# State-space steps on 8 channels x 16 states, causal masks in 32-row tiles, bias rows in bf16, and a new order of turns

### Which function is being tuned?

```python
def _L3_attn_ref(hidden_states, in_proj_w, conv_w, ...):
    x, z = jnp.split(hidden_states @ in_proj_w.T, 2, axis=-1)   # 256 channels each
    ...                                                         # 4-tap causal convolution
    x = jax.nn.silu(xc)
    dt_r, Bm, Cm = jnp.split(x_dbl, [H_DT, H_DT + H_DS], axis=-1)   # 16 + 16 + 16 per head
    delta = jax.nn.softplus(delta + dt_proj_b.reshape(N_HEADS, H_DIN))
    def step(s, inp):                                           # state: 64 channels x 16 per head
        dA = jnp.exp(d_t[..., None] * A)
        s = s * dA + (d_t * u_t)[..., None] * B_t[:, :, None, :]
        return (s, jnp.einsum('bhdn,bhn->bhd', s, C_t))
    _, ys = lax.scan(step, s0, scan_in)
    ...
def _L1_attn_ref(hidden_states, w_attn, b_attn, w_proj, b_proj):
    ...
    w = jnp.where(mask > 0, w, NEG)                             # mask: lower triangle
    w = jax.nn.softmax(w, axis=-1)
    ...
    return attn @ w_proj.T + b_proj
...
    x = x + _L3_attn_ref(_layernorm(x, axis=-1), ...)
```

### What was edited?

In the state-space section a step now holds 8 channels x 16 states on the partitions, for two such sets of 8 channels side by side. B and C are brought to all partitions once for each section (`s_rep`, copied from PSUM to SBUF by ScalarE), and what is spread out in each pair of steps is delta and delta x u, by fp32 matmuls of 32 rows that stand in the four row groups of TensorE. The products with C are added over states by `sel_sum`, whose four matmuls write 32 partitions each. The three-part rows and their arithmetic are gone. A causal mask is added by four bf16 matmuls of 32 x 32 per bank, which leave out the columns on the side where the mask is zero. Bias rows are split into three bf16 rows at the start of the program. The strings of turns are replaced; TensorE's has 1,448 "w" for 1,193 in the loop's body (run three times) and 1,370 for 1,308 at the end. The order on VectorE changes too: the product for the next step stands between a scan and the product behind it, and one signal from TensorE stands for two steps' sums.

```diff
-    c["causal"] = np.where(i >= j, 0.0, -1e9).astype(np.float32)
-    c["causal_T"] = np.where(i <= j, 0.0, -1e9).astype(np.float32)
+    q32 = (p % 32)[:, None, None] + 32 * np.arange(4)[None, :, None]
+    c["causal"] = np.where(q32 >= np.arange(L), 0.0, -1e9).astype(np.float32).reshape(128, 4 * L)
+    c["causal_T"] = np.where(q32 <= np.arange(L), 0.0, -1e9).astype(np.float32).reshape(128, 4 * L)
...
-    row = np.arange(96)[:, None, None]
-    c["sel_state"] = ((row % DS == np.arange(DS)[None, :, None]) &
-                      (row % 32 // DS == np.arange(128)[None, None, :] // 64)).astype(np.float32)
+    k4 = np.arange(4)[None, :, None]
+    c["sel_channel"] = (p[:, None, None] % 32 == 8 * k4 + np.arange(128)[None, None, :] // DS).astype(np.float32)
+    c["sel_sum"] = (8 * k4 + p[:, None, None] // DS == np.arange(32)[None, None, :]).astype(np.float32)
...
-                    def bias_row(pe, t, row, start=True):
-                        w = row.shape[-1]
-                        pe.matmul(t[:, 0:G * w].rearrange("p (s f) -> p s f", s=G), ones_row[:],
-                                  spread(row, G), start=start, stop=False, skip_group_check=True)
+                    def bias_row(pe, t, name):
+                        k = BIASES.index(name)
+                        pe.matmul(row_tiles(t), ones_row_bf[:], spread(bias_bf[:, k * D:(k + 1) * D], G), start=True,
+                                  stop=False, skip_group_check=True)
...
-                        def masking(pe, t, turned, s):
+                        def masking(pe, t, turned, s, j):
                             v = row_tiles(t)
                             last = None
                             if mask == "causal":
-                                last = pe.matmul(v, ident_bf[:], spread((causal_T_bf if turned else causal_bf)[:], NI),
-                                                 start=False, stop=True, skip_group_check=True)
+                                r = slice(32 * j, 32 * j + 32)
+                                for c in range(4):
+                                    part, cols = slice(32 * c, 32 * c + 32), slice(0, 32 * c + 32) if turned else slice(32 * c, L)
+                                    last = pe.matmul(v[part, :, cols], ident32_bf[r, :],
...
+                                                     spread((causal_T_bf if turned else causal_bf)[r, c, cols], NI),
+                                                     start=False, stop=True, skip_group_check=True)
...
+                            yield
+                            pe.wait_ge(ev(nm + ".xc"), 2 + before(nm + ".xc"))
+                            t = P.open(pe, nm + ".dtr")
...
-                            for k, c in pairs:
-                                yield
...
-                                                  start=True, stop=True), f"{nm}.rows{k}{c}")
+                                last = pe.matmul(t[quads[c], :], W["s_x"][:, c * 32:c * 32 + 32], xc[:, c, :], start=True,
+                                                 stop=True, skip_group_check=True)
+                            P.close(last, nm + ".dtr")
+                            def widened(c):
+                                yield
+                                t = [P.open(pe, f"{nm}.wide{2 * c + h}", width=2 * N) for h in range(2)]
+                                for m in range(2):
+                                    for h in range(2):
+                                        r = slice(64 * h, 64 * h + 64)
+                                        w = W["s_rep"][r, (2 * c + m) * 128:(2 * c + m + 1) * 128]
+                                        ins = pe.matmul(t[h][:, m * N:(m + 1) * N], w, xc[r, c, :], start=True, stop=True,
+                                                        skip_group_check=True)
+                                        if m == 1:
+                                            P.close(ins, f"{nm}.wide{2 * c + h}")
+                            yield from widened(0)
+                            yield
+                            P.wait_given(pe, nm + ".dtr")
+                            t = [P.open(pe, f"{nm}.dt{c}") for c in range(2)]
...
+                                P.close(pe.matmul(t[c], W["s_dt"][quads[c], :], dtr[quads[c], :], start=True, stop=True,
+                                                  skip_group_check=True), f"{nm}.dt{c}")
+                            yield from widened(1)
+                            yield
                             total = P.open(pe, nm + ".sum", hold=True, width=2 * N)
...
-                            def add_up(k):
...
+                            def spread_out(c, k):
+                                names = [f"{nm}.{x}.{c}.{k}.{half}" for half in range(2) for x in ("d", "u")]
+                                t = [P.open(pe, n, width=2 * N) for n in names]
+                                for turn in range(2):
+                                    for a in range(4):
+                                        x = (a + turn) % 2
+                                        src = delta if x == 0 else du
+                                        ins = pe.matmul(t[2 * (a // 2) + x][:, a % 2 * N:(a % 2 + 1) * N],
+                                                        W["sel_channel"][quads[a], k, :], src[quads[a], c, :], start=True,
+                                                        stop=True, skip_group_check=True)
+                                        if turn == 1:
+                                            P.close(ins, names[2 * (a // 2) + x])
+                                    if turn == 0:
+                                        ins.then_inc(ev(nm + ".half"), 1)
+                                        yield
+                                        pe.wait_ge(ev(nm + ".half"), 4 * c + k + 1 + before(nm + ".half"))
+                            def add_up(c, k):
+                                if k == 0:
                                     pe.matmul(total[:, c * N:(c + 1) * N], skip_diag[:, c, :], xc[:, c, :], start=True, stop=False,
                                               skip_group_check=True)
-                                P.wait_given(pe, f"{nm}.bc2.{c}.{n}")
-                                for j in range(2):
-                                    last = pe.matmul(total[:, c * N:(c + 1) * N], ident[:], yc[:, k % RING, j, :], start=False,
-                                                     stop=n == DS - 2 and j == 1, skip_group_check=True)
-                                if k < len(steps) - 1:
+                                pe.wait_ge(ev(nm + ".yc"), 8 * c + 2 * k + 2 + before(nm + ".yc"))
+                                for a in range(4):
+                                    last = pe.matmul(total[quads[a], c * N:(c + 1) * N], W["sel_sum"][:, k, :],
+                                                     yc[:, a // 2, a % 2, :], start=False, stop=k == 3, skip_group_check=True)
+                                if (c, k) != (1, 3):
                                     last.then_inc(ev(f"{u}.sum"), 1)
                                 else:
                                     P.close(last, nm + ".sum")
...
-                                    pe.wait_ge(ev(nm + ".parts"), 1 + before(nm + ".parts"))
-                                for m in (1, 2):
+                            pairs = [(c, k) for c in range(2) for k in range(4)]
+                            for n, pair in enumerate(pairs):
+                                yield
+                                if n == 0:
+                                    pe.wait_ge(ev(nm + ".start"), 1 + before(nm + ".start"))
+                                yield from spread_out(*pair)
+                                if n >= 1:
                                     yield
-                                    t = P.open(pe, f"{nm}.bc{m}.{c}.{n}", width=2 * N)
-                                    for j in range(2):
-                                        last = pe.matmul(t[:, j * N:(j + 1) * N], sel_state[:, n + j, :],
-                                                         parts[0:96, m - 1, c, :], start=True, stop=True,
-                                                         skip_group_check=True)
-                                    P.close(last, f"{nm}.bc{m}.{c}.{n}")
-                                if k >= 1:
-                                    yield
-                                    add_up(k - 1)
-                            yield
-                            add_up(len(steps) - 1)
+                                    add_up(*pairs[n - 1])
+                            yield
+                            add_up(*pairs[-1])
...
-                            for k, c in pairs:
...
-                            act.wait_ge(ev(nm + ".high"), 4 + before(nm + ".high"))
-                            for k, c in pairs:
-                                P.wait_given(act, f"{nm}.rows{k}{c}")
-                            act.copy(parts[32:64], rest[32:64])
```

(95 more changed lines are left out.)

286 lines of the change are left out of this document (134 added, 152 removed).

### What does the profiler show before the change?

The page is one execution under the profiler, slowest core; times in us unless marked ns, Lnnn a source line. Parts: engine busy times, 40 slices in busy tenths (PEclk is TensorE's granted clock), DMA queues, the critical chain, the costliest instruction groups (busy, mean ns, idle before and its releaser), DMA issues. The chain is left out here.

```text
span 4099.9 us, 100990 instructions
## 1 busy us (share of the span) xinstructions
PE 3809.7 (93%) x41447; PEld 2740.3 (67%) x41447; DVE 3002.7 (73%) x7740; ACT 1911.3 (47%) x4424; POOL 640.6 (16%) x924
## 2 busy tenths in 40 slices
PE   4899989999999989999989998999999999999987
PEld 3576666676666676676767666676766667666765
DVE  5668777686877868778776877868787687876762
ACT  2355444545336453464435644355543645335441
POOL 2110212111120121202111020210212012120003
PEclk6899989999999989999899998999999999999998
DMA  3300000000000000000000000000000000000012
GB/s 96 80 2 1 10 1 10 1 5 6 5 7 1 9 2 9 2 2 9 2 10 2 1 10 1 10 2 1 10 1 10 1 9 2 7 2 1 4 37 69
DMA packets 52824, 46.00 MB, mean 11 GB/s; under 512 B 8354, under 2 KB 48914, under 8 KB 52126
## 3 DMA queue, kind: packets, MB, share of 16 engines
q1 hardware_dynamic: 48076, 32.94, 3.0%
q0 software_dynamic: 2560, 5.79, 0.4%
q10 hardware_dynamic: 1714, 0.63, 0.1%
HBM read 27.25 MB, written 12.62 MB: 10 GB/s over the span
## 5 line engine op out<-in xcount | busy, mean ns | idle before, releaser
L2560 PE MATMUL banks<-ident_bf 128*128 128x256 bf16 x4887 | 699.3, 284 | 56.0 <-issue 21.7
L2560 PEld LDWEIGHTS banks<-ident_bf 128*128 128x128 bf16 x4887 | 486.5, 103 | 196.1 <-issue 58.4
L1014 DVE TENSOR_REDUCE scratch<-banks 128x4 f32<-128x512 f32 x512 | 324.0, 684 | 91.0 <-PE banks L838 37.8
L865 PE MATMUL banks<-scratch 32*128 32x512 f32 x2048 | 346.2, 655 | 8.5 <-DVE scratch L1849 5.1
L980 ACT ACTIVATE scratch<-banks 128x512 f32<-128x512 f32 x512 | 269.0, 601 | 154.6 <-PE banks L835 73.3
L1698 PE MATMUL banks<-scratch,w_ident 128*128 128x256 f32 x1024 | 283.4, 401 | 56.2 <-DVE scratch L1849 55.3
L423 ACT ACT_TABLE_LOAD x254 | 325.9, 1283 | 12.0 <-PE banks L1190 7.4
L1843 DVE TENSOR_TENSOR_SCAN scratch<-scratch 128x512 f32<-128x512 f32 x256 | 314.3, 1228 | 10.8 <-ACT scratch L1786 5.9
L1786 ACT ACTIVATE scratch<-scratch,ssm_A 128x256 f32<-128x256 f32 x512 | 229.2, 501 | 183.6 <-DVE scratch L1843 171.8
L686 POOL TENSOR_TENSOR 0_rstd<-0_var,minus_half 128x2 f32<-128x2 f32 x96 | 77.8, 810 | 1177.3 <-DVE 0_var L704 954.9
L1363 ACT ACTIVATE scratch<-banks,w_e_b 128x256 f32<-128x256 f32 x448 | 193.6, 475 | 143.6 <-PE banks L1319 142.5
(11 more groups left out here) (513 smaller groups left out, 7708.7 us busy)
## 6 DMA issues: line engine op xcount, KB each, us to landing
expert_in<-scratch SPq DMA_DIRECT2D x1, 4112.0 KB, 27.1
experts<-in_e_W SPq DMA_DIRECT2D x14, 256.0 KB, 5.6
scratch<-expert_in SPq DMA_DIRECT2D x2, 1542.0 KB, 12.2
w_e_W<-in_e_W SPq DMA_DIRECT2D x3, 704.0 KB
experts<-in_e_w SPq DMA_DIRECT2D x1, 1792.0 KB, 7.9
experts<-in_e_w SPq DMA_DIRECT2D x2, 896.0 KB, 11.9
scratch<-expert_in SPq DMA_DIRECT2D x2, 514.0 KB, 4.2
1_xres<-in_x SPq DMA_DIRECT2D x8, 128.0 KB, 2.5
```

The lines of the kernel that those rows point to most:

```text
L865: last = pe.matmul(row_tiles(t), lhs[r, col(s)], rhs[r, s], start=True, stop=letter == "S" and mask is None, skip_group_check=True)
L1014: P.give(dve.tensor_reduce(negm[:, s, NI * j:NI * j + NI], row_tiles(t), X, ALU.max, negate=True), f"{nm}.S{s}{j}")
L2560: pe.matmul(banks[:, bank, 0:N].rearrange("p (s f) -> p s f", s=G), ident_bf[:], spread(ident_bf[:], G), start=True, stop=True, skip_group ...
```

### How long did it take before?

| | before |
|---|---|
| median of three runs | 4099.26 us (4098.33 to 4102.58) |
| profiled execution, its time and its span | 4101.76 us, 4099.9 us |
| TensorE matmuls busy | 3809.7 us (93%), 41,447 records |
| of which the matmuls of line 2560 ("w") | 699.3 us, 4,887 records |
| VectorE busy | 3002.7 us (73%) |
| ScalarE busy | 1911.3 us (47%) |
| scan of the state (line 1843, VectorE) | 314.3 us, 256 of 1228 ns |
| product ahead of the scan (line 1837) | 174.4 us, 256 of 681 ns |
| product behind it (line 1849) | 175.4 us, 256 of 685 ns |
| mean granted TensorE clock | 0.951 of full speed |

### Faster or slower?

Slower: a run takes 1.8% more time than it did.

The changed kernel takes 4174.93 us (median of four runs, 4170.01 to 4178.4) against 4100.6 us of the kernel before on the same chip: ratio 1.0182, 95% interval 1.017 to 1.0195. It is slower by 1.8%, where 3985 us was forecast.

What follows compares the result with a forecast made beforehand. In the state-space section it took both engines to stand at the front and VectorE to bound the steps. Gains of 60 (front), 30 (sums), 20 (masks) and 5 us (bias rows) summed to 115, giving 3985 us, range 3895 to 4060.

Steps and rivals of the forecast that it cites:

- the front: Start of the state-space section: VectorE's chain of three-part rows goes; 76 us on the path, 60 us counted as gain.
- the sums: TensorE's sums in the state-space section become 32-partition matmuls, 283.4 us to about 107; 30 us counted as gain.
- masks: Causal masks in the attentions become four times as many, shorter matmuls; estimated gain 40 us, of which 20 count.
- bias rows: Bias rows, split into bf16 rows at the program's start, were put at 5 us of gain.
- the sum: Total of the counted gains over the kernel: 115 us.
- The strongest way to the other side: State-space steps: product behind the scan waits for the previous pair's sum; 154 us cost, ending at 4138; slower: 0.09.
- as long as VectorE makes them: State-space steps: VectorE's three instructions keep their sizes, so a step stays at about 2.6 us.
- some 160: TensorE time saved by the new sums, in us, in stretches that VectorE bounds; 30 us counted.

### Why was the prediction wrong?

**The main cause.** The new order of turns costs more than the new code gives, outside the state-space section. In the time in which neither stream is in that section ("the rest"), the old code took 2658.0 us of the program in the old order and 2764.1 in the new one; the new code took 2635.2 in the old order and 2726.9 in the new one. So the order, the added identity matmuls included, costs 106.1 us with the old code and 91.7 with the new, and the code gives back 22.8 and 37.2. From the kernel before to the changed one the rest grew by 68.9 of the 76.7 us by which the profiled span grew. A pass of the loop grew by 32.5 us, 28.1 of them in the rest, where the trace shows TensorE standing (23.2 us per pass before, 48.7 after) and 10.4 us more of identity matmuls against 7.8 us less of all others. TensorE's clock was at half its speed there for 73.4 us per pass where it was 20.5.

**What in the order.** TensorE waits at the transposes of the `L0_delta` section for ScalarE and VectorE: 72.1 us over the program, where the kernel before waited 17.4 us at the same two lines. These stands came with the new order and the old code too, and went back with the new code in the old order (67.6 and 17.3 us). Before, another section's matmuls were placed there among the identity matmuls; now nearly only the identity matmuls are left, and then nothing. With the number of identity matmuls put back to the old one the kernel took 4150.4 us instead of 4174.9, ratio to the kernel before 1.0139 instead of 1.0182: a quarter (by the ratios) to a third (by the times) of the loss goes with their number, and what remains lies in the places of the other turns. With one long stretch of the old order put into the new, the kernel took 4196.7 us, and the stands moved to the seams of that stretch. No single place was found that makes the loss, and which engine's turns make it was not separated.

**The step that failed.** The prediction took durations out of a list of rows (60 us for the front, 30 for the sums, 20 for masks, 5 for bias rows) and added them up to a gain of 115 us, "the sum". That step takes for granted that all other work stays as it was. But two streams share every engine, and the new strings place the turns of all twelve sections, not of one. The strings are replaced for every engine, and the sum put that at nothing without a reason; it measured 92 to 106 us of loss outside the state-space section. The strongest way to the other side that was named, the product behind the scan waiting for the sum of the pair before, was another one. That wait is real, 31.0 us, but with a third slot for this product it fell to 0.5 us and the kernel took 4174.9 us, as without it.

**The front: as counted.** The prediction counted 60 us for the arithmetic on three-part rows that is gone from the front of the section. From the end of the last convolution to the first product of the steps VectorE's path took 17.5 us before and 13.4 after (means over the 16 sections, from the traces). That is 4.1 x 16 = 66 us. That the chain alone makes the difference is not shown: in the two kernels that crossed code and order, with makeshift turns in this section, the same path took 18.9 us with the new code and 21.9 with the old.

**The steps: "as long as VectorE makes them" failed.** Summed from the three instructions, a step was put at 2.6 us, before and after. Where VectorE waits for nothing, the new step is faster. Near the end of the program, VectorE's timeline before (start, us, line):

```profile
3951.01 1.23 DVE L1843 TENSOR_TENSOR_SCAN scratch<-scratch 128x512 f32<-128x512 f32 x1
3952.27 0.69 DVE L1849 TENSOR_TENSOR scratch<-scratch,banks 128x512 f32<-128x512 f32 x1
3952.87 0.68 DVE L1837 TENSOR_TENSOR scratch<-scratch,banks 128x512 f32<-128x512 f32 x1
3953.59 1.23 DVE L1843 TENSOR_TENSOR_SCAN scratch<-scratch 128x512 f32<-128x512 f32 x1
```

and after:

```profile
4019.51 1.22 DVE L1881 TENSOR_TENSOR_SCAN scratch<-scratch 128x512 f32<-128x512 f32 x1
4020.65 0.67 DVE L1871 TENSOR_TENSOR scratch<-banks,scratch 128x512 f32<-128x512 f32 x1
4021.23 0.68 DVE L1889 TENSOR_TENSOR scratch<-scratch 128x512 f32<-128x512 f32 x1
4021.83 1.22 DVE L1881 TENSOR_TENSOR_SCAN scratch<-scratch 128x512 f32<-128x512 f32 x1
```

From scan to scan it is 2.58 us before and 2.32 after. In the company of the other stream, though, the 16 steps of a section take 65.6 us after and 59.8 before (means over the first 14 sections; the last two run into each other after the change): 5.8 us more, while the front gives 5.1 in the same sections. VectorE is busy about as long in them (56.2 against 55.4 us), but stands 9.4 us instead of 4.4. Over the program it stands 44.7 us for TensorE's spreading ahead of the first product and 30.4 for the sums ahead of the second. So VectorE did not set the length of the steps any more. Whether the order or the new code makes them longer in company is not settled: the two kernels that crossed code and order had to be given makeshift turns inside this section and took 407.7 and 455.4 us per pass there, where the kernel before took 366.2 and the changed one 370.6.

**Sums, masks, bias rows.** The sums fell by 197 us of TensorE's busy time (283.4 to 86.6; 107 was the estimate, which makes 176 us less and not the "some 160" of the prediction). The prediction counted 30 us of it; no run had the new sums alone, and the state-space stretches as a whole got 7.7 us longer. The masks, put at 20 us of gain, gave nothing, although they freed more of TensorE than the 40 us estimated (136.4 to 60.3 us): in the kernel before with the new masks alone the time was 4103.7 us, ratio 1.0013 (1.0003 to 1.0024). The bias rows had no run of their own.

**What stays open.** No run here has the new code in an order that suits all of it, so it isn't shown that this code can go below 4100 us. It is shown that outside the state-space section the old order is better for the new code too, by 92 us over the program.

### What carries over to other kernels?

When a change replaces the order in which shared engines are issued to, that order is a change to every section, and it needs a term of its own: look at what the new order puts beside each known wait, in the unchanged sections first. Removed busy time is a gain only if the order lets some other work move up; here TensorE was rid of 160 us of work other than identity matmuls and the kernel got slower. To tell code from order, cross them and compare by stretch, since the totals of such crossings are spoiled by the stretch in which the turns had to be made to fit.

### What did the runs show of the hardware?

- Three instructions of VectorE of the same size take 2.58 us or 2.32 us a step in two orders. In the rows above, the instruction behind a scan starts 1.26 us after it where it reads the scan's result and 1.14 us where it does not; a scan starts 0.72 us after the product that it reads, and 0.60 us after one that it does not. With an independent instruction between, each of the two is 0.12 us shorter. For the first, that points to the dependence, since both instructions behind the scan read a PSUM bank; the product just ahead of a scan reads a bank before the change and none after it, so there the operand could make it too.
- Nearly the same busy time of TensorE went with very different clocks: 590.2 us per pass outside the state-space section before, with 20.5 us at half clock, and 592.8 us after, with 73.4. Over the whole program, with the mean granted clock at 0.951 and 0.937 and full and half the only levels, the half-speed time is 2 x 0.049 x 4100 = 402 us before and 2 x 0.063 x 4177 = 526 us after. The sum of the stands does not tell it either: with fewer identity matmuls TensorE stood 57.7 us in that part and the clock was at half for 56.3.
- Bf16 matmuls of 32 x 32 on different rows and columns run side by side. The masks of four banks took 1.04 us as four matmuls of 128 rows and 512 columns, and 0.42 us as sixteen on 32 rows of 512, 384, 256 and 128 columns. TensorE's timeline before, and with the new masks alone:

```profile
2583.65 1.04 PE L835 MATMUL banks<-causal_bf,ident_bf 128*128 128x512 bf16 x4
```

```profile
2580.55 0.42 PE L841 MATMUL banks<-causal_bf,ident_bf 32*32 32x512 bf16 x16
```

  A view by shape hides this: for the transposed masks it has 68.3 us before and 32.0 + 28.1 + 23.7 + 19.6 = 103.4 with the new masks alone, but these four groups overlap, and counted once they are 32.7 us. The kernel's time did not change with it.
